# A language-model block on one core: units 9 and 10 of the first group split, and the last weight casts moved to slot 9

**Trace summary.** How to read it: one execution, slowest core, us unless ns; L and a number is a source line. 1 busy time by engine, 2 the same in 40 slices (tenths; PEclk the granted TensorE clock), 3 DMA queues, 4 the chain that set the end, 5 groups by cost and what they waited for, 6 DMA issues and landing times.

```text
span 225.7 us, 3081 instructions
## 1 busy us (share of the span) xinstructions
PE 214.8 (95%) x1045; PEld 176.7 (78%) x1045; DVE 176.6 (78%) x327; ACT 166.7 (74%) x253; POOL 91.5 (41%) x71
## 2 busy tenths in 40 slices
PE   0998899999999999999999999999999999999995
PEld 0976776888678887888888888888888888888885
DVE  3568689999796798775997798776997775999644
ACT  2078889989587777779687777779687787756840
POOL 4756709969688220203078420203073200222220
PEclk9999999999999999999999999999999999999999
DMA  2299318000001006600001006600000005700001
GB/s 43 62 305 374 100 54 322 0 3 0 0 0 35 15 0 189 232 4 1 0 1 35 15 0 190 232 3 0 0 1 0 3 0 182 241 0 3 0 0 47
DMA packets 11966, 15.18 MB, mean 67 GB/s; under 512 B 1888, under 2 KB 8623, under 8 KB 11951
## 3 DMA queue, kind: packets, MB, share of 16 engines
q1 hardware_dynamic: 10942, 13.80, 18.8%
q0 software_dynamic: 512, 1.05, 1.7%
q10 hardware_dynamic: 496, 0.15, 0.3%
HBM read 13.87 MB, written 1.11 MB: 66 GB/s over the span
## 4 chain that ended last, share of the span: by engine, by line
PE 88%; ACT 3%; DVE 3%; issue 1%; SPq 1%; POOL 1%; DMA 1%; ACTq 0%; POOLq 0%
PE hid L947 12%; PE hid L952 12%; PE hid L948 12%; PE y L987 12%; PE y L988 12%; PE y L992 12%; PE hid L1013 2%; PE pa L896 2%; PE hid L998 2%; PE y L982 2%; PE pa L905 1%; PE pa L887 1%; PE pa L926 1%; PE pa L920 1%; PE pa L880 1%
## 5 line engine op out<-in xcount | busy, mean ns | idle before, releaser
L521 ACT ACTIVATE g_full<-hid,small_t 128x512 f32<-128x512 f32 x120 | 80.3, 688 | 30.6 <-PE hid L952 27.1
L711 DVE TENSOR_TENSOR g_lo<-g_full,g_hi 128x1024 fp32r<-128x1024 f32 x60 | 81.9, 1366 | 15.0 <-ACT g_hi L531 14.2
L406 POOL TENSOR_TENSOR acc<-acc,part 128x512 f32<-128x512 f32 x23 | 33.9, 1475 | 88.3 <-DVE part L721 88.3
L947 PE MATMUL hid<-x_hi,w_hi 128*128 128x512 f32 (+1 forms) x132 | 53.0, 402 | 0.8 <-ACT x_hi L501 0.8
L952 PE MATMUL hid<-x_lo,w_hi 128*128 128x512 f32 (+1 forms) x132 | 50.5, 386 | 0.0
L948 PE MATMUL hid<-x_hi,w_lo 128*128 128x512 f32 (+1 forms) x132 | 50.5, 383 | 0.0
L987 PE MATMUL y<-g_hi,w_hi 128*128 128x512 f32 x120 | 48.5, 404 | 0.0
L988 PE MATMUL y<-g_hi,w_lo 128*128 128x512 f32 x120 | 46.9, 391 | 0.0
L531 ACT ACTIVATE g_hi<-g_full 128x1024 fp32r<-128x1024 f32 x39 | 41.3, 1060 | 1.1
L992 PE MATMUL y<-g_lo,w_hi 128*128 128x512 f32 x120 | 37.2, 391 | 0.0
L399 POOL TENSOR_TENSOR w_lo<-w_raw,w_hi 128x512 fp32r<-128x512 f32 x15 | 26.0, 1750 | 9.5 <-DVE xn L630 7.3
(11 more groups left out here) (121 smaller groups left out, 211.1 us busy)
## 6 DMA issues: line engine op xcount, KB each, us to landing
leaf_bc<-leaf_scratch SPq DMA_DIRECT2D x16, 512.0 KB, 5.4
w_raw<-in_L_ffn_w_dram SPq DMA_DIRECT2D x16, 256.0 KB, 5.9
out_dram<-h SPq DMA_DIRECT2D x3, 256.0 KB, 7.1
h<-in_L_tok_w_dram,ids_cols POOLq DMA_INDIRECT x12, 3.3
out_dram<-h SPq DMA_DIRECT2D x2, 64.0 KB, 1.6
out_dram<-h ACTq DMA_DIRECT2D x2, 64.0 KB, 1.6
wv_rows<-in_L_attn_Wv_dram SPq DMA_DIRECT2D x1, 64.0 KB
h<-in_L_tok_w_dram,ids_first POOLq DMA_INDIRECT x4, 2.5
```

Of the source, the lines that this page charges most:

```text
L406: nc.gpsimd.tensor_tensor(acc[:, :], acc[:, :], part[:, e % 2, :], ALU.add).then_inc(added, 1)
L521: last = nc.scalar.activation(to[:, t * N:(t + 1) * N], hid[u % 2][:, t * N:(t + 1) * N], ACT.Gelu, bias=b1_t(e, kp * UT + t))
L711: dve.tensor_tensor(g_lo[:, u % HS, :], g_full[:, u % 2, :], g_hi[:, u % HS, :].bitcast(f32), ALU.subtract).then_inc(g_lo_done, 1)
L947: mm(dst, w_hi, x_hi[:, toks], start=True, stop=False)
```

**Old kernel.**

- time, median of 3 (lowest to highest): 227.49 us (227.06 to 227.96)
- profiled execution: time, span: 227.49 us, 225.7 us
- granted TensorE clock: full speed in all 40 slices
- busy TensorE, VectorE, ScalarE, GpSimd: 214.8, 176.6, 166.7, 91.5 us
- chain that ended last, by engine: TensorE 88%, ScalarE 3%, VectorE 3%

**Task.**

```python
h = take(tok_w, x)                                   # 16 sequences x 128 tokens x 128
h = h + attention(layernorm(h))
f = layernorm(h)
a = gelu(einsum('nd,edh->neh', f, w1) + b1)          # 8 experts, 128 -> 512
y = einsum('neh,ehd->ned', a, w2) + b2               # 512 -> 128
h = h + einsum('ned,ne->nd', y, leaf_probs(f, rw, rb))
```

**Modification.** Units 9 and 10 of the first group are no longer taken whole. Their gelu goes to `g_full`, VectorE casts it to `g_hi` and computes `g_lo`, and TensorE runs six products in place of two fp32 ones. VectorE's casts of weight tiles 14 and 15 go from slot 7 to slot 9, and GpSimd's subtractions of these tiles from slots 8 and 9 to slot 9.

```diff
         def in_whole(g, u):
-            return token_wise(g, u) or g == 0 and u in (9, 10)
+            return token_wise(g, u)
...
-            later_tiles = {0: (5,), 1: (6, 7), 2: (8,), 3: (9,), 4: (10,), 5: (11,), 6: (12,), 7: (13,), 8: (14,), 9: (15,)}
+            later_tiles = {0: (5,), 1: (6, 7), 2: (8,), 3: (9,), 4: (10,), 5: (11,), 6: (12,), 7: (13,), 9: (14, 15)}
...
-            tiles_high = {2: (12,), 6: (13,), 7: (14, 15)}
+            tiles_high = {2: (12,), 6: (13,), 9: (14, 15)}
```

**After the run.** Run time stayed within half a per cent, up by 0.31%.

The change makes the kernel slower by a third of a per cent: 228.06 us against 227.33 us, medians of 22 runs each, ratio 1.0031 with a 95% interval of 1.0024 to 1.0038, that is 0.5 to 0.9 us.

What follows compares the result with a forecast made beforehand. TensorE was taken to set the time, busy 215 of 226 us and without idle time at 55 to 70 us. Terms -0.7 + 1.2 + 0.5 = +1.0 us gave 228.5 us, range 226.8 to 229.8.

Steps and rivals of the forecast that it cites:

- Two split units save TensorE 0.7 us: Down projections of units 9 and 10: TensorE's stretch falls from 1.95 to 1.59 us, saving 0.36 us each, 0.7 together.
- Unit 11's low part comes at 66.8 us, where TensorE wants it at 65.6: a stall of 1.2 us: Before unit 11's subtraction, VectorE gets 3.8 us of new work, less 1.25 idle, plus 0.9 wait; TensorE stalls 1.2 us.
- counter-case: Weight casts, 1.5 us each, shrink to 0.4 once GpSimd waits for them; TensorE never waits; 226.8 us, no separate chance given.
- wait of 0.9 us for the probabilities: VectorE reaches the transposed probabilities earlier and waits about 0.9 us for them, added to the time of unit 11's low part.
- GpSimd's late subtractions delay the reciprocal deviation and cost 0.5 us: Tiles 14 and 15's high parts come about 7 us later; normalized rows are late for slot 12's transpose: some 0.5 us.
- The account ended at slot 12: The last loss counted was some 0.5 us, at slot 12's transpose of the normalized rows; the sum was +1.0 us.
- The other side: Strongest opposing case: weight casts shrink to 0.4 us, TensorE never waits, only 0.7 us saving is left: 226.8 us.

**Why the prediction was right in its outcome, and where its steps missed.**

The prediction said 228.5 us, 1.0 us above the time before, by three terms; the kernel took 228.06 us against 227.33, 0.5 to 0.9 us more. The main cause is VectorE's new work: two high casts and two subtractions, 4.9 us. They make its results late, directly and by pushing GpSimd's additions onto other instructions of VectorE, and TensorE, which sets the time, waits in four places. The number that shows it: with the products and the moved weight casts of the change kept, but without this work on VectorE, the kernel takes 226.23 us, 0.42% less than before (interval 0.29 to 0.56%); with the work it takes 0.31% more. (That kernel runs the same six products on old data and leaves the two units' own activations out.) About 0.9 us are gained on TensorE and about 1.6 us are given back.

- *Two split units save TensorE 0.7 us.* Right. With only the products of the two units changed, the kernel took 226.45 us, 0.6 to 1.3 us less, and its trace shows 0.71 us. A whole down projection held TensorE for 61.16 - 59.21 - 0.23 = 1.72 us, two fp32 products of 0.86 us; six fp32r products take 1.37 us (66.78 - 65.41), 0.228 each. The Trainium skill, "FP8 and Floating Point Precision", section TensorE Precision Notes, counts four passes for a true fp32 product. The trace agrees: 0.86 is 3.8 times 0.228.
- *No term for what the moved weight casts give TensorE.* The whole gain in the trace is 0.87 us, not 0.7. The rest comes from the move: VectorE has the attention's transposed probabilities ready earlier, and the 0.31 us that TensorE's weight load waited for them before are gone. With only the weight casts moved, TensorE was 0.15 us earlier in the trace. The prediction had read TensorE as without idle time there; its products were busy all the time, and the wait was in the loads between them.
- *Unit 11's low part comes at 66.8 us, where TensorE wants it at 65.6: a stall of 1.2 us.* The mechanism was right, the size was not. The low part came at 66.03 us in a trace that runs 0.3 us late, and TensorE lost 0.47 us. Two errors partly cancelled: the new work took 4.9 us in place of 3.8, mainly since the first subtraction ran beside GpSimd (2.19 us, not 1.22); and the weight casts, which the sum left at 2.94 us, shrank to 0.75, as GpSimd, out of work, was waiting for them. The prediction named this shrinking, but only in its counter-case. Its wait of 0.9 us for the probabilities came as forecast (0.86).
- *GpSimd's late subtractions delay the reciprocal deviation and cost 0.5 us.* The 0.49 us of waiting at that transpose came, but the step named the wrong engine, so the figure was luck. GpSimd was done and had waited 0.50 us for VectorE's variances before it began:

```profile
61.82 2.67 POOL L399 TENSOR_TENSOR w_lo<-w_raw,w_hi 128x512 fp32r<-128x512 f32 x2 [3.36 <-DVE w_hi L754]
64.99 1.92 POOL L390 TENSOR_TENSOR rstd_ffn<-veps_ffn,neg_half 128x4 f32<-128x4 f32 x1 [0.50 <-DVE veps_ffn L624]
66.89 2.09 POOL L406 TENSOR_TENSOR acc<-acc,part 128x512 f32<-128x512 f32 x1
```

  Moving the casts and these subtractions alone left the time where it was (227.27 us, ratio 0.9996, interval 0.9983 to 1.0008). VectorE began the normalization at 67.74 us, 0.8 us after GpSimd's result was there, and it ran beside GpSimd's addition and took 2.09 us; before it was this row:

```profile
66.61 1.11 DVE L630 TENSOR_SCALAR xn<-h,moment_ffn,rstd_ffn 128x128 f32<-128x128 f32 x4
```

  With VectorE relieved of its new work the normalization took 2.09 us too, but it began at 64.48 us and nothing waited.
- *The account ended at slot 12, at about 70 us.* This is what the sum left out. TensorE lost another 0.52 us at the transposes of the leaves and of the next normalized rows, at 83.9 and 87.4 us. VectorE's backlog as such was gone by then: at 73 and 78 us it waited for ScalarE. But its late variances had held up GpSimd's list and moved an addition there from 70.97 to 73.62 us, onto a cast that grew from 0.80 to 1.69 us, and the next addition fell on a subtraction that grew from 1.23 to 1.95. The overlarge first stall hid that: -0.7 + 1.2 + 0.5 = +1.0 was forecast, -0.87 + 0.47 + 0.55 + 0.52 = +0.67 happened. That the forecast came within 0.3 us of the measured difference is in part luck.
- *The other side: the casts shrink, TensorE never waits, 226.8 us.* The casts did shrink, to 0.4 us each, but that was not enough against 4.9 us of new work.

What the move of the weight casts is worth shows without it: with the units split and the casts left in slot 7 the kernel took 231.07 us, ratio 1.0154. With the units' high casts on ScalarE instead the change took 227.21 us, ratio 0.9983 (0.9973 to 0.9994), slightly faster than before. That took 1.5 us of work from VectorE and gave 0.9 us of time: the losses up to 70 us fell from 1.02 to 0.30 us, the 0.52 us in the second group stayed. What remains open is how the 1.5 us of loss would divide between the sheer amount of work and the overlaps with GpSimd; no run separated these. Nor did any run have the weight casts as late as 61 us without the new work; that they cost nothing there rests on GpSimd's wait of 0.50 us above.

**What to carry to other kernels.**

When work goes from a saturated engine to one that is 75 to 80% busy, the mean share says little: follow the receiving engine's queue, and look at every result that the saturated engine takes on the way. Price each of its instructions by the row that has the same neighbour running, and price again what is moved, since its neighbour changes too. A short idle stretch of the receiving engine is not the end of the account: here VectorE had caught up at 73 us and fell behind again, as the work that it had delayed on a third engine came to lie beside its own. A gain on the limiting engine can be lost where the engines that feed it have no slack.

**What the runs showed of the hardware.**

Instructions of VectorE and GpSimd on the same memory took far longer side by side than alone: the weight cast of 128x512 took 1.51 us beside a GpSimd subtraction and 0.42 alone, the 128x1024 subtraction 2.19 against 1.22, the four row normalizations 2.09 against 1.11, all of it in one of the four (1.32 against 0.34). GpSimd's own 128x512 subtraction took from 1.26 us to 2.28. The Trainium skill, "SBUF — State Buffer", section SBUF: two separate sides, says that the two engines share a pair of ports under an exclusive lock, which VectorE needs for an instruction with two inputs in SBUF, against one of GpSimd that reads there, or in a mode that uses both ports, and that the one that comes second waits out the other's instruction. The trace agrees: the cast grew by 1.1 us, nearly one whole GpSimd subtraction of 1.26 us. No run shows which mode the casts ran in.

How much the order matters through this: the same two weight casts cost 2.94 us in slot 7 and 0.75 us in slot 9 of the change, where GpSimd had run dry. The slot alone does not do it: with the two units whole, the casts in slot 9 came earlier, beside an addition of GpSimd, and took 1.99 us.
